# Causal attention scores in 64-column tiles of two heads, started 8 slots later

## The diff under test

- A bank of row scores holds 64 queries of two heads: head 0 of a pair on partitions 0 to 63, head 1 on 64 to 127, each written by its own 64-column tile. Column scores are the same with 64 keys. Blocks of 64 leave less above the diagonal, and a group takes nine banks instead of ten. A group still has 10 slots, of which the tenth is empty.
- The mask is 64 wide and is added once per half.
- VectorE reduces each block on its own, straight into `row_max`: 15 reductions a group, and no folding of `max_block`.
- The values of two heads stand block-diagonally in `v_aug` (keys of one head on partitions 0 to 63, of the other on 64 to 127). One 32-column tile of `pv_bank` thus holds two heads, and a bank eight. The products, the copy, the turn and the division come once per half of the heads (20 slots) instead of once per group, and the value products in five bursts.
- `T_ROW` goes from 98 to 106. `T_MAX` and `T_COL` keep their distance to it; `T_OC` stays at 173.
- The dummy products (`busy`) keep their 256 columns.

```diff
@@ -19,7 +19,10 @@
 HD = D // H
 HG = 4
 NG = H // HG
-NU = 10
+NQ = 8
+HP = P // 2
+NU = 9
+SLOTS = 10
 PARTS = 3
 
 NS = PARTS * (PARTS + 1) // 2
@@ -32,12 +35,20 @@
 RMS_EPS = 1e-8
 LOADS = 2 * (PARTS + 1)
 
-WEIGH = ((0, 0, 256), (0, 256, 512), (1, 128, 320), (1, 320, 512), (2, 256, 512), (3, 384, 512))
-BURSTS = {0: (0, 1, 2), 4: (3, 4, 5)}
-
-
-
-PERIOD = NG * NU
+
+ROW_UNITS = (((0, 7, 0),), ((1, 7, 0),), ((0, 6, 0), (0, 0, 448)), ((1, 6, 0), (1, 0, 448)),
+             ((0, 5, 0), (0, 1, 384)), ((1, 5, 0), (1, 1, 384)), ((0, 4, 0), (0, 2, 320)),
+             ((1, 4, 0), (1, 2, 320)), ((0, 3, 0), (1, 3, 256)))
+COL_UNITS = (((0, 0, 0),), ((1, 0, 0),), ((0, 7, 0), (0, 1, 64)), ((1, 7, 0), (1, 1, 64)),
+             ((0, 6, 0), (0, 2, 128)), ((1, 6, 0), (1, 2, 128)), ((0, 5, 0), (0, 3, 192)),
+             ((1, 5, 0), (1, 3, 192)), ((0, 4, 0), (1, 4, 256)))
+PROB_AT = {(pair, i): (k, c0) for k, unit in enumerate(COL_UNITS) for pair, i, c0 in unit}
+
+BURSTS = {3: 0, 5: 1, 7: 2, 9: 3, 11: 4}
+BURST_TILES = ((0,), (1, 7), (2, 6), (3, 5), (4,))
+NBURST = len(BURSTS)
+
+PERIOD = NG * SLOTS
 DEPTH = 5
 T_LOAD = 0
 T_LN0 = 5
@@ -82,13 +93,13 @@
 T_STORE_K = 88
 T_STACK_K = 92
 T_GATE1 = 104
-T_ROW = 98
-T_MAX = T_ROW + NU
-T_COL = T_ROW + 2 * NU
-T_PV = T_COL + NU + 1
-T_TURN = T_PV + len(WEIGH)
-T_LOAD_GB = T_TURN + NU * (NG - 1)
-T_OC = T_TURN + NU * (NG - 1) + 8
+T_ROW = 106
+T_MAX = T_ROW + SLOTS
+T_COL = T_ROW + 2 * SLOTS
+T_PV = T_COL + SLOTS
+T_TURN = T_PV + SLOTS + 2
+T_LOAD_GB = 165
+T_OC = T_TURN + 2 * SLOTS + 5
 T_X3 = T_OC + 7
 T_LN3 = T_X3 + 2
 T_STD3 = T_X3 + 4
...
@@ -200,16 +211,15 @@
         q_stack = sb("q_stack", [P, 2, H // 2, L], BF16)
         k_stack = sb("k_stack", [P, 2, H, L], BF16)
         neg_one = sb("neg_one", [PARTS, L], BF16)
-        v_aug = sb("v_aug", [P, 2, NT, H, 32])
-        row_max = sb("row_max", [P, 2, HG, NT])
-        max_rest = sb("max_rest", [P, HG, NT])
-        max_block = sb("max_block", [P, HG, NT])
+        v_aug = sb("v_aug", [P, 2, NQ, H // 2, 32])
+        row_max = sb("row_max", [P, 2, 2, NQ])
+        max_rest = sb("max_rest", [P, 2, NQ])
         max_wide = sb("max_wide", [P, P], BF16)
-        max_part = max_wide[:, 0:HG * PARTS * NT].rearrange("p (h j t) -> p h j t", h=HG, j=PARTS)
-        max_rows = sb("max_rows", [HG * PARTS * NT, 2, P], BF16)
+        max_part = max_wide[:, 0:2 * PARTS * NQ].rearrange("p (n j i) -> p n j i", n=2, j=PARTS)
+        max_rows = sb("max_rows", [2 * PARTS * NQ, 2, P], BF16)
         o_heads = sb("o_heads", [P, L])
-        denom = sb("denom", [P, NT, HG])
-        denom_inv = sb("denom_inv", [P, NT, HG])
+        denom = sb("denom", [P, NT, 2 * HG])
+        denom_inv = sb("denom_inv", [P, NT, 2 * HG])
         o_tok = sb("o_tok", [P, NT, D])
         o_ch = sb("o_ch", [P, L])
 
...
@@ -408,10 +427,10 @@
                     sp.wait_ge(s["max_copied"], G + 1)
                     stand_alone(sp, G)
                     for head in range(HG):
-                        t, half = 2 * g + head // 2, head % 2
-                        n = PARTS * NT * head
-                        load(q_stack[KA + PARTS * half:KA + PARTS * (half + 1), q, t, :],
-                             max_rows[n:n + PARTS * NT, g % 2, :], "max_loaded")
+                        pair, half = head // 2, head % 2
+                        n = PARTS * NQ * pair
+                        load(q_stack[KA + PARTS * half:KA + PARTS * (half + 1), q, 2 * g + pair, :],
+                             max_rows[n:n + PARTS * NQ, g % 2, HP * half:HP * (half + 1)], "max_loaded")
                 if T == T_OUT:
                     sp.wait_ge(s["x4_done"], b + 1)
                     stand_alone(sp, b)
...
@@ -630,13 +647,12 @@
 
             def stage(b, q, T):
                 g, k = group_at(T, T_COL)
-                if k is not None:
+                if k is not None and k < NU:
 
                     G = NG * b + g
-                    if k == 0:
-                        act.wait_ge(s["pv_done"], floor0(G - 1))
+                    act.wait_ge(s["pv_step"], floor0(NBURST * (2 * b + g // 2 - 1) + k // 2 + 1))
                     act.wait_ge(s["col_ready"], NU * G + k + 1)
-                    nc.scalar.activation(probs[:, g % 2, k], col_bank[k % 2][:, :], ACT.Exp)\
+                    nc.scalar.activation(probs[:, g % 2, k], col_bank[(g + k) % 2][:, :], ACT.Exp)\
                         .then_inc(s["exp_done"], 1)
                 if T == T_SQ:
                     act.wait_ge(s["h_done"], b + 1)
@@ -671,11 +687,13 @@
                     nc.scalar.activation(qk_full[:, 1], front[:, :], ACT.Copy).then_inc(s["k_full"], 1)
                     first_part(1, b)
                 elif T == T_V:
-                    act.wait_ge(s["pv_done"], floor0(NG * (b - 1)))
+                    act.wait_ge(s["pv_step"], floor0(2 * NBURST * (b - 1)))
                     act.wait_ge(s["v_ps"], b + 1)
-                    nc.scalar.activation(v_aug[:, q, :, :, 0:HD],
-                                         end[:, :].rearrange("p (t h d) -> p t h d", t=NT, h=H),
-                                         ACT.Copy).then_inc(s["v_done"], 1)
+                    for half in range(2):
+                        rows = slice(HP * half, HP * (half + 1))
+                        nc.scalar.activation(v_aug[rows, q, :, :, 16 * half:16 * half + HD],
+                                             end[rows, :].rearrange("p (i t d) -> p i t d", i=NQ, d=HD),
+                                             ACT.Copy).then_inc(s["v_done"], 1)
                 elif T == T_OC:
                     act.wait_ge(s["oc_ps"], b + 1)
                     nc.scalar.activation(o_ch[:, :], end[:, :], ACT.Copy).then_inc(s["oc_done"], 1)
@@ -695,13 +713,12 @@
                     G = NG * b + g
                     act.wait_ge(s["max_loaded"], floor0(16 * HG * (G - 1)))
                     act.wait_ge(s["max_ps"], G + 1)
-                    nc.scalar.activation(max_rows[:, g % 2], turn_b[0:HG * PARTS * NT, 0:P],
+                    nc.scalar.activation(max_rows[:, g % 2], turn_b[0:2 * PARTS * NQ, 0:P],
                                          ACT.Copy).then_inc(s["max_copied"], 1)
-                g, k = group_at(T, T_TURN)
+                h, k = half_at(T, T_TURN)
                 if k == 0:
-                    G = NG * b + g
-                    act.wait_ge(s["turn_ready"], G)
-                    act.wait_ge(s["pv_done"], G + 1)
+                    act.wait_ge(s["turn_ready"], 2 * b + h)
+                    act.wait_ge(s["pv_step"], NBURST * (2 * b + h + 1))
                     nc.scalar.activation(o_heads[:, :], pv_bank[:, :], ACT.Copy).then_inc(s["o_copied"], 1)
 
             iterations(act, stage)
...
@@ -752,34 +769,26 @@
             pe.wait_ge(s["ones_loaded"], 16 * 4)
             busy(72, pv_bank)
 
+            def mask(dst, places, m, done):
+                first, step = places[0], places[-1] - places[0]
+                for half in range(2):
+                    out = blocks(dst[HP * half:HP * (half + 1), :])[:, first:first + step + 1:max(step, 1)]
+                    mm = pe.matmul(out, identb[:, 0:HP], m[:, 0:len(places), :], start=False, stop=True,
+                                   skip_group_check=True)
+                mm.then_inc(s[done], 1)
+
             def row_unit(b, q, g, k):
 
                 G = NG * b + g
                 pe.wait_ge(s["row_read"], floor0(NU * G + k - 1))
-                dst = row_bank[k % 2]
-
-                def scores(c0, t, half, tile, start):
-                    pe.matmul(dst[:, c0:c0 + P * (tile + 1)],
-                              q_stack[0:KA, q, t, P * tile:P * (tile + 1)],
-                              k_stack[0:KA, q, 2 * t + half, 0:P * (tile + 1)], start=start, stop=False,
-                              skip_group_check=True)
-
-                def mask(out, m):
-                    return pe.matmul(out, identb[:, :], mask_row[:, 0:m, :], start=False, stop=True,
-                                     skip_group_check=True)
-
-                if k < 4:
-                    scores(0, 2 * g + k // 2, k % 2, 3, True)
-                    mm = mask(dst[:, 3 * P:], 1)
-                elif k < 8:
-                    scores(0, 2 * g + (k - 4) // 2, k % 2, 2, True)
-                    scores(3 * P, 2 * g + (k - 4) // 2, k % 2, 0, False)
-                    mm = mask(dst[:, 2 * P:], 2)
-                else:
-                    scores(0, 2 * g, k - 8, 1, True)
-                    scores(2 * P, 2 * g + 1, k - 8, 1, False)
-                    mm = mask(tiles(dst[:, :])[:, 1::2], 2)
-                mm.then_inc(s["row_ready"], 1)
+                dst = row_bank[(g + k) % 2]
+                for n, (pair, i, c0) in enumerate(ROW_UNITS[k]):
+                    for half in range(2):
+                        t, size = 2 * g + pair, HP * (i + 1)
+                        pe.matmul(dst[HP * half:HP * (half + 1), c0:c0 + size],
```

(178 more changed lines are left out.)

## What the kernel has to compute

```
x = x + ga * scan_block(h)        # layer 0: RMS norm, projections, a gated scan over 512 steps
x = x + gb * ffn(h)               # r = sigmoid(xr @ Wr.T); r * (relu(xk @ Wk.T)^2 @ Wv.T)
x = x + ga * attention(h)         # layer 1: 16 heads of 8 channels
x = x + gb * ffn(h)

attention:  q, k, v = split_heads(x @ Wq.T), split_heads(x @ Wk.T), split_heads(x @ Wv.T)
            sim = q k^T / sqrt(8), the causal part above the diagonal at -max
            p = exp(sim - max(sim));  out = (p / (sum(p) + exp(denom_bias))) @ v
            return out @ Wo.T + bo
```

## Where the time went without the edit

| | before |
|---|---|
| median of 3 | 622.95 us |
| lowest and highest | 621.05 and 623.68 us |
| the profiled execution, own time | 622.52 us |
| the profiled execution, span | 620.7 us |
| mean granted TensorE clock | 0.924 |
| TensorE busy | 525.2 us, 85% |
| TensorE weight loads busy | 334.5 us, 54% |
| VectorE busy | 395.3 us, 64% |
| ScalarE busy | 307.8 us, 50% |
| GpSimd busy | 243.5 us, 39% |
| chain that ended last | PE 45%, DVE 16%, DMA 13%, SPq 9%, issue 9%, ACT 4%, POOL 3% |

### Profiler output for the unedited kernel

One profiled execution on the slowest core, in us unless ns is written; L12 is line 12 of the kernel. 1 busy time (PEld: TensorE's weight loads), 2 busy tenths in 40 slices (PEclk: granted clock), 3 DMA queues, 4 the chain that ended last, 5 costly groups with the idle time before them and its releaser, 6 DMA issues.

```text
span 620.7 us, 13191 instructions
## 1 busy us (share of the span) xinstructions
PE 525.2 (85%) x4540; PEld 334.5 (54%) x4540; DVE 395.3 (64%) x1002; ACT 307.8 (50%) x563; POOL 243.5 (39%) x377
## 2 busy tenths in 40 slices
PE   7678677876998799879888999889988995899985
PEld 5566354343655455546545565545565654566564
DVE  6455437765777587757857686868676863677422
ACT  0021402463666366636564467536764674467731
POOL 4345604551555175515544354444543340220211
PEclk9899886677999799889989799989998999899999
DMA  4200250053005201430027002610160017000000
GB/s 120 69 18 0 60 118 23 18 130 53 23 19 134 52 25 35 121 67 23 4 75 145 13 12 64 138 25 20 46 143 15 2 48 145 12 2 24 3 22 17
DMA packets 39230, 32.32 MB, mean 52 GB/s; under 512 B 5621, under 2 KB 37878, under 8 KB 39166
## 3 DMA queue, kind: packets, MB, share of 16 engines
q1 hardware_dynamic: 39166, 31.49, 21.8%
HBM read 19.43 MB, written 11.56 MB: 50 GB/s over the span
## 4 chain that ended last, share of the span: by engine, by line
PE 45%; DVE 16%; DMA 13%; SPq 9%; issue 9%; ACT 4%; POOL 3%; DVEq 0%; POOLq 0%; ACTq 0%
PE pv_bank L826 10%; SPq L301 9%; DMA k_stack<-k_parts 8%; PE row_bank L762 8%; PE col_bank L793 6%; PE end L721 4%; DVE max_block L1056 4%; PE front L721 3%; DMA k_parts<-qk_part 3%; DVE stats L1014 3%; PE row_bank L768 2%; PE col_bank L799 2%; PE front L715 2%; DVE ffn_out L1032 2%; PE front L907 2%
## 5 line engine op out<-in xcount | busy, mean ns | idle before, releaser
L639 ACT ACTIVATE probs<-col_bank 128x512 f32<-128x512 f32 x320 | 186.9, 594 | 125.7 <-PE col_bank L799 120.4
L762 PE MATMUL row_bank<-k_stack,q_stack 96*128 96x384 bf16 (+3 forms) x512 | 131.3, 319 | 44.1 <-DMA k_stack<-k_parts 31.3
L1053 DVE TENSOR_REDUCE row_max<-row_bank 128x1 f32<-128x512 f32 x128 | 86.9, 687 | 116.4 <-PE row_bank L768 115.2
L793 PE MATMUL col_bank<-q_stack,k_stack 102*128 102x128 bf16 (+3 forms) x512 | 127.8, 311 | 10.1 <-ACT probs L639 10.0
L1056 DVE TENSOR_REDUCE max_block<-row_bank 128x4 f32<-128x512 f32 x128 | 86.8, 683 | 31.0 <-PE row_bank L768 30.8
L762 PEld LDWEIGHTS row_bank<-k_stack,q_stack 96*128 96x128 bf16 x512 | 43.6, 100 | 96.7 <-issue 28.6
L826 PE MATMUL pv_bank<-probs,v_aug 128*32 128x256 f32 (+2 forms) x1536 | 90.8, 374 | 0.0
L768 PE MATMUL row_bank<-mask_row,identb 128*128 128x256 bf16 (+1 forms) x320 | 84.5, 264 | 0.0
L799 PE MATMUL col_bank<-mask_col,identb 128*128 128x256 bf16 (+1 forms) x320 | 82.7, 259 | 0.0
L793 PEld LDWEIGHTS col_bank<-q_stack,k_stack 102*128 102x128 bf16 x512 | 49.4, 100 | 38.6 <-ACT probs L639 16.7
L826 PEld LDWEIGHTS pv_bank<-probs,v_aug 128*32 128x32 f32 x1536 | 45.8, 116 | 42.3 <-issue 26.1
(11 more groups left out here) (156 smaller groups left out, 777.2 us busy)
## 6 DMA issues: line engine op xcount, KB each, us to landing
k_stack<-k_parts SPq DMA_DIRECT2D x16, 384.0 KB
q_parts<-qk_part SPq DMA_DIRECT2D x8, 384.0 KB, 2.6
q_stack<-q_parts SPq DMA_DIRECT2D x16, 192.0 KB
k_parts<-qk_part SPq DMA_DIRECT2D x8, 384.0 KB, 3.9
mod<-mod_rows SPq DMA_DIRECT2D x8, 320.0 KB, 3.2
x_in<-in_L_attn_x SPq DMA_DIRECT2D x8, 256.0 KB, 2.7
q_stack<-q_parts SPq DMA_DIRECT2D x16, 128.0 KB
k_parts<-qk_part SPq DMA_DIRECT2D x8, 256.0 KB, 4.9
```

Source lines behind the costliest of these rows:

```text
L639: nc.scalar.activation(probs[:, g % 2, k], col_bank[k % 2][:, :], ACT.Exp)\
L762: pe.matmul(dst[:, c0:c0 + P * (tile + 1)], q_stack[0:KA, q, t, P * tile:P * (tile + 1)], k_stack[0:KA, q, 2 * t + half, 0:P * (tile + 1)] ...
L793: pe.matmul(dst[:, c0:c0 + L - P * tile], k_stack[0:KB, q, 2 * t + half, P * tile:P * (tile + 1)], q_stack[0:KB, q, t, P * tile:L], start= ...
L1053: nc.vector.tensor_reduce(dst[:, k, 3:4], src[:, :], AX_X, ALU.max)\
```

## A guess before measuring

The prediction took TensorE, busy for 85% of the span, as the main limit. Savings of 31 + 42 + 15 = 88 us, counted at 60% as 53 us, gave 570 us, range 542 to 602.

## On the chip

Change in run time: -3.1%.

| | before | after |
|---|---|---|
| median | 623.32 us (4 runs) | 604.30 us (4 runs) |
| ratio, 95% interval | | 0.969 (0.9654 to 0.9725) |
| profiled execution, own time and span | 622.52, 620.7 us | 604.39, 602.6 us |
| mean granted TensorE clock | 0.924 | 0.922 |
| TensorE busy | 525.2 us | 498.4 us |

The account below looks back on a forecast made before the run.

Parts of the forecast that it names:

- the wait for the keys goes: Ahead of the row scores, nearly all of TensorE's 31.3 us idle time on the transfer of the stacked keys should go.
- 8 slots are enough: Starting the row scores 8 slots later, at well over 1 us each, should give the keys' transfer about 12 us more.
- some microseconds more: TensorE's clock has been low after gaps, a query product taking 2.07 us against 0.86; some microseconds should come back.
- no change: VectorE's row-bank reads: 4608 instead of 5120 elements a group, but 15 pieces instead of 10, so no change expected.
- 42 us for the score products: Score and mask products on TensorE: 1536 columns less per group and pass, 0.66 us, times 64 about 42 us.
- 15 us for value products and turns: TensorE's value products and the halved turns were to save about 15 us more.
- the feared case: The 64-column halves take turns: 11264 columns against 7168, 113 us more, about 700 us; chance of slower overall 0.09.
- one share of 60%: Of the 88 us taken from TensorE, 60% was counted, 53 us, as other chains fill in; TensorE's chain part is 45%.

## Looking back

### Why the prediction missed its range

**The main cause.** The change gained 19 us (623.3 to 604.3 us, with 570 us forecast and 602 us as the upper end) because the row scores start later, when more of the way of the stacked keys through DRAM is done. The tiles gained nothing. The row scores started at slot 98 before and start at slot 106 after. The kernel before with nothing but this start moved to slot 102 took 604.9 us, as much as the whole change. With the new tiles and the start left at slot 98 the kernel took 621.3 us, a ratio of 0.997 (0.994 to 1.001) to before.

**Confirmed: the wait for the keys goes, and 8 slots are enough.** TensorE had stood idle for 31.3 us ahead of the row scores with the transfer of the keys as releaser. After the change this releaser is gone from its waits, and DMA and the SyncE queue fell from 22% to 2% of the chain.

**The size came out, the way to it did not.** The forecast took 31 us for this wait and counted 60% of it, 19 us. The later start gave 18.4 us with the old tiles (604.9 us at slot 102) and 17.0 with the new (621.3 to 604.3). But little of it is idle time won back. The four slots with the old tiles took 5.2 us from TensorE's idle time and 13.2 us from its busy time, with the same products, at a granted clock of 0.943 for 0.924; the eight slots with the new tiles took 0.2 and 13.2 us, at 0.922 for 0.902. In the trace of the kernel before, TensorE ran at 1.2 instead of 2.4 GHz around the first row scores of all eight batches, 54 us in all, where the waits for the keys were 2.9 to 8.1 us long; after the change no batch has such a stretch there. The prediction had the lower clock after gaps only as "some microseconds more". In the changed kernel other slow stretches came up, 96 us in all as before (97), so the mean clock did not move (0.924 and 0.922). That the size agrees is in part luck.

**Missed: VectorE became the next limit.** Of the 17.0 us with the new tiles the last four slots gave 1.4 us (605.7 to 604.3), although TensorE's wait for the keys, still 21.7 us at slot 102, vanished in them. TensorE then waited 38.2 us for VectorE's reads of the row scores, 32.8 us for those of the first eight banks of a group and 5.4 for that of the last. With reads of 64 instead of 512 columns of a bank (short reads; the row maxima were a constant) the changed kernel took 568.6 us, 35.7 us less, and with them the move from slot 98 to 106 was worth 30.3 us with the old tiles (597.2 to 566.9 us). The prediction said of VectorE "no change". That was right of its busy time (395.3 to 378.1 us) and wrong of the path, where it rose from 16% to 27% of the chain. The Trainium skill, in "TensorEngine Tiling (Array Packing)", section "PSUM Bottleneck", says that tiling makes TensorE faster but not the reading of PSUM, which may become the limit after a fourfold speedup. The trace agrees as to the reads: those of a bank of 512 columns take 0.68 us with either tiles. They weighed on the old tiles too, as short reads gained 26.1 us in the kernel before. It was not the splitting of the reads: with one reduction a bank instead of two the kernel took 604.0 us.

**The step that failed: 42 us for the score products and 15 us for value products and turns.** The narrow tiles do what was expected of them. Units follow each other by 0.28 us for 640 columns where the old ones took 0.33 us for 768, so the two 64-column halves stream side by side, and the feared case, halves that take turns, did not come. The same page of the Trainium skill, section "Theoretical Speedup", gives up to two times for a dimension of at most 64; the trace agrees, with 0.28 us where halves in turn would take 0.55 us at the old 0.43 ns a column. Taken by themselves, overlaps counted once, the score and mask products kept TensorE busy for 255 us before and 216 us after, 39 us less, and the value products, the turns of their results and the product that makes the values for 15.0 us less. What failed is the sum that put these 57 us into the time. With the same start and the same reads, old tiles against new, in us of the profiled executions:

| start, reads | TensorE busy | TensorE idle | granted clock | span |
|---|---|---|---|---|
| 98, full | 525.2, 511.6 | 95.5, 104.4 | 0.924, 0.902 | 620.7, 616.0 |
| 102, full | 512.0, 492.7 | 90.3, 110.3 | 0.943, 0.930 | 602.3, 603.0 |
| 102, short | 505.1, 490.0 | 79.2, 103.0 | 0.939, 0.926 | 584.3, 593.0 |
| 106, short | 497.0, 481.4 | 68.3, 86.5 | 0.954, 0.942 | 565.3, 567.9 |

TensorE's whole busy time fell by 13.6 to 19.3 us and not by 57, its idle time grew by 8.9 to 23.8 us, and its granted clock was lower in each pair. At slot 98, busy time times granted clock falls from 485 to 461 us, so by this estimate the tiles saved 24 us at the full clock; about 10 of them went to the lower clock and 9 to idle time. By the medians the tiles were worth 2.0 us at slot 98 (within the interval), -0.9 us at 102 with full reads and -7.8 with short ones, and -1.7 us at 106 with short reads.

Where the idle time comes from is known in part. With the new tiles at 102 and short reads, 23 of the chain's 65 us for a batch hold no TensorE work: the SyncE queue issues transfers of the maxima, the queries and the keys, and the keys go out and come back. Products that finish sooner only wait longer for the keys there (28.9 us for 23.3 with the old tiles). At 98 that wait is shorter with the new tiles (26.7 us for 31.3); what grew most is a wait of the feed-forward products for VectorE (11.3 us for 3.1). The new order also has a wait that the old one lacks, for the copies of the maxima ahead of the turns of the weighted values, which share a bank with them and now come one slot ahead instead of six; it is 9.9 us at slot 102 with short reads, but 2.5 and 1.1 us at 98 and 106 with full ones. At 106 with short reads the waits for the maxima's path to the column scores and for the row banks grew from 10.2 to 33.4 us. That this path is what binds there is read from the waits; no run shortened it. No run separates the clock from the waits either, and how the old tiles do at slot 106 with full reads was not run.

**Also wrong: one share of 60% for both parts.** It was taken from TensorE's 45% of the chain as if each saved microsecond had the same chance to count. It gave 19 us for the wait and 34 for the tiles; measured were 17 to 18 and nothing. The 34 us are the distance between 570 us and 604.

### What to carry to other kernels

When the chain runs through a transfer, an instruction queue and back to TensorE, move the consumer later in the order of work before making its products cheaper; here four slots were worth as much as the slots and a rewrite of the tiles together. Look at the granted clock behind each long wait, as products behind it can run at the lower clock, and their cost adds to the wait. In a kernel where all engines walk one list of slots, a saving on one engine shortens the slots, and every hand-off that is laid out in slots (a transfer, a read of a bank, a split on a slow engine) has less time; check how many microseconds each has left. Try the cheap part of a change alone, and test a part on both sides of the limits that surround it: a gap of 20 us between two kernels with short reads that differed in tiles and slots (588.6 and 568.6 us) was the slots alone, as the old tiles with the later start took 566.9 us.

### What the runs showed of the hardware

- Two reductions of VectorE that follow each other overlap: a pair over 384 and 128 columns takes 0.76 us, while their means are 0.557 and 0.281 us. One over 512 columns takes 0.68 us, so splitting a read cost 0.08 us and not 0.15.
- Relieving VectorE alone moved the kernel before by 26 us (623.3 to 597.2), though TensorE's waits for its reads were only 11 us there (4.0, 3.6 and 3.5 us). Of the 26.1 us in the profiled spans 16.8 are busy time of TensorE (525.2 to 508.4 us), at a granted clock of 0.939 for 0.924.
- After a wait of 2.9 us for the keys TensorE's granted clock was 0.54 for 7 us (342 to 349 us in the kernel before), and then 1.00. With the start four slots later the mean of the span was 0.943 for 0.924, with the same products.
- Two 64-column tiles written in turn stream side by side: 640 columns in each half every 0.28 us, 0.44 ns a column, where 128-column tiles took 0.33 us for 768.
